# A small audio tower on one core: second half in two pairs of chunks, quartered TensorE products, four new engine orders

## The diff under test

- First attention: the key layer is folded into the query weight (Wk and Wq are multiplied once at the start), and the keys are the normalised tokens plus 1/64, made by GpSimd. The block-diagonal tile `diag` and the doubled tile `twice` are gone.
- Products of one sequence are 64x64 (or 45x64) blocks on a quarter of the array, interleaved over the two row halves and, for a pair of chunks or for scores beside values, over all four quarters.
- Phase encoders: each 128x128 block-diagonal product becomes two 64x64 ones; those of the query and of the key are issued together on the four quarters.
- First layers of the gated experts and second layer of the shared part: 64 rows by 128 columns in fp32, one product per row half, in place of 128 rows (the experts': two fp32r passes). The split and the DMAs of `x4` are gone, as is the hi/lo split ahead of the third centring.
- The phase attention and the gated network run on chunks 0 and 1, then 2 and 3; the first pair is woven into the routed network of chunks 2 and 3.
- The order of every engine is written out, one call per operation; the PSUM plan is a fixed table. ScalarE's tables switch twice each way instead of once. For the first pair, the two gate weights come from a tanh of the gap.

```diff
-    for name, wn in (("q", "Wq"), ("k", "Wk")):
-        mm(ps((n, c)), w(wn), x1[:, c, 0:CW], ...)
+    def query(c):
+        mm(ps(t), Wqk[:, :], x1[:, c, 0:CW], start=True, stop=True)
+    def keys_out(c):
+        pool.tensor_scalar(xk[:, c, :], x1[:, c, 0:CW], 1.0 / D, None, ALU.add)
...
-    products(("s", c), q, diag)          # 8 products 128x64, 90 columns
-    values(("v", c), x1, Wvl[:, :])      # 8 products 128x64, 128 columns
+    def scores_and_values(c):
+        for b in range(CB):
+            for h in range(HALVES):
+                mm(ps(("s", c), half[1 - h])[:, b * TOK:(b + 1) * TOK],
+                   q[half[h], c, b * TOK:b * TOK + D], xk[half[h], c, b * TOK:(b + 1) * TOK])
+            for h in range(HALVES):
+                mm(bank_v[half[h], b * D:(b + 1) * D],
+                   x1[half[h], c, b * TOK:b * TOK + D], Wvl[half[h], half[h]])
...
-    nc.tensor.transpose(bank[...][:, i * P:i * P + P], twice[:, c, g], w("ident"))
+    def turned(c, b):
+        for h in range(HALVES):
+            mm(ps(("pt", c), half[h])[:, b * TOK:(b + 1) * TOK],
+               e[keys[1 - h], c, b * TOK:b * TOK + D], w("ident", D * (1 - h), TOK, keys[1 - h]))
+    def weighed(t, b, flip):
+        for h in range(HALVES):
+            mm(ps(t, half[h])[:, b * TOK:(b + 1) * TOK], v[keys[h ^ flip], c, b, :],
+               pT[keys[h ^ flip], c, b * TOK:(b + 1) * TOK])
...
-    mm(ps(t), w(n[0] + "w1"), x3[:, c, 0:CW])
+    def quads(straight, crossed):
+        for t, weight, x, flip in (straight, crossed):
+            for h in range(HALVES):
+                mm(ps(t, half[h ^ flip]), w(weight, half[h].start, D, half[h]), x[half[h], t[1], 0:CW])
...
-    mm(ps(t), e1s[:, 0, x, :], xs[:, 0, h, c, :], start=True, stop=False)
-    mm(ps(t), e1s[:, 1, x, :], xs[:, 0, h, c, :], start=False, stop=True)
+    def expert_first(c, x):
+        for h in range(HALVES):
+            mm(ps(t), w("eW1", x * P, P, half[h]), x4[half[h], c, 0:CW], start=True, stop=True)
...
-    mm(ps((n, c)), w("sW2", h * P, P), s1[:, c, :])
+    mm(ps((n, c)), w("sW2", h * P, P, half[h]), s1[half[h], c, :])
...
+    # part of TensorE's written order
+    routed_out(2, 3)
+    scores_pair(0)
+    routed(3)
+    hidden(3, 0)
+    hidden(3, 4)
+    hidden(3, 1)
+    hidden(3, 5)
+    retrieve_pair(0)
+    routed_out(3, 0)
+    centre(4, h3, 0)
```

More of the change, by code:

```diff
@@ L301, in audio_tower_kernel, with group @@
         half = [slice(D * h, D * h + D) for h in range(HALVES)]
+        keys = [slice(D * h, D * h + TOK) for h in range(HALVES)]
+        def group(g):
+            return slice(g * GT // 2, (g + 1) * GT // 2)
         block = ctx.enter_context(nc.Block())
@@ L312, in _ @@
             sp.dma_start(W[:, CUT2:PACKW], wpack[:, CUT2:PACKW]).then_inc(w_loaded[2], 16)
[L314 to L325, removed]
+            for c in each:
+                for part, src, ready, count in ((0, xh, xh_ready, c + 1), (1, xl, xl_ready[c], 1)):
+                    sp.wait_ge(ready, count)
+                    for h in range(HALVES):
+                        copies = 2 if part == 0 else 1
+                        sp.dma_start(xs[half[part], 0:copies, h, c, :].bitcast(F32),
+                                     src[half[h], c, :].bitcast(F32).rearrange("p (i n) -> p i n", i=1)
+                                     .broadcast_to([D, copies, CW])).then_inc(split_moved[c], 16)
             for c in each:
@@ new lines, in turn_and_weigh @@
+            def turn_and_weigh(c):
+                pe.wait_ge(p_ready, c + 1)
+                evacuated(pe, ("v", c - 1))
+                evacuated(pe, ("pt", c - 1))
+                claim(pe, ("pt", c))
+                claim(pe, ("pv", c - 1))
+                for b in range(CB):
+                    last_t = turned(c, b)
+                    last_p = weighed(("pv", c - 1), b, 0)
+                last_t.then_inc(full(("pt", c)), 1)
+                last_p.then_inc(full(("pv", c - 1)), 1)
@@ L492, in one_hot_rows, with routed @@
                     last.then_inc(full(t), 1)
+            def routed(c):
+                pe.wait_ge(weights_split, FIRST_SPLIT)
+                pe.wait_ge(split_moved[c], 64)
+                for h in range(HALVES):
+                    evacuated(pe, ("oh", c, h))
             def hidden(c, i):
@@ new lines, in encode_first, with encode_second @@
+            def encode_first(c):
+                evacuated(pe, ("cen3", c))
+                quads((("q1", c), "qw1", x3, 0), (("k1", c), "kw1", x3, 1))
+            def encode_second(c):
+                evacuated(pe, ("q1", c))
+                evacuated(pe, ("k1", c))
+                claim(pe, ("q2", c))
+                claim(pe, ("k2", c))
+                for h in range(HALVES):
+                    last_q = mm(ps(("q2", c), half[h]), w("qw2", D * h, D, half[h]), q1[half[h], c, 0:CW],
+                                start=True, stop=True)
+                for h in range(HALVES):
+                    last_k = mm(ps(("k2", c), half[1 - h]), w("kw2", D * h, D, half[h]), k1[half[h], c, 0:CW],
+                                start=True, stop=True)
+                last_q.then_inc(full(("q2", c)), 1)
+                last_k.then_inc(full(("k2", c)), 1)
@@ new lines, in values_pair @@
+            def values_pair(g):
+                pair = [(2 * g + f, f) for f in range(2)]
+                last = {}
+                for c, _ in pair:
+                    evacuated(pe, ("cen3", c))
+                for c, _ in pair:
+                    claim(pe, ("v3", c))
+                for b in range(CB):
+                    for c, flip in pair:
+                        for h in range(HALVES):
+                            last[c] = mm(bank[plan[("v3", c)][0]][half[h ^ flip], b * D:(b + 1) * D],
+                                         x3[half[h], c, b * TOK:b * TOK + D], w("vw", D * h, D, half[h]),
+                                         start=True, stop=True)
+                for c, _ in pair:
+                    last[c].then_inc(full(("v3", c)), 1)
@@ new lines, in scores_pair @@
+            def scores_pair(g):
+                pair = [(2 * g + f, f) for f in range(2)]
+                last = {}
+                pe.wait_ge(kf_ready, 2 * g + 2)
+                pe.wait_ge(qf_ready, 2 * g + 2)
+                for c, _ in pair:
+                    claim(pe, ("st", c))
+                for b in range(CB):
+                    for c, flip in pair:
+                        for h in range(HALVES):
+                            last[c] = mm(ps(("st", c), half[h ^ flip])[:, b * TOK:(b + 1) * TOK],
+                                         kf[half[h], c, b * TOK:b * TOK + D], qf[half[h], c, b * TOK:(b + 1) * TOK],
+                                         start=True, stop=True)
+                for c, _ in pair:
+                    last[c].then_inc(full(("st", c)), 1)
@@ new lines, in retrieve_pair @@
+            def retrieve_pair(g):
+                pair = [(2 * g + f, f) for f in range(2)]
+                last = {}
+                for c, _ in pair:
+                    evacuated(pe, ("v3", c))
+                    evacuated(pe, ("st", c))
+                for c, _ in pair:
+                    claim(pe, ("ret", c))
+                for b in range(CB):
+                    for c, flip in pair:
+                        last[c] = weighed(("ret", c), b, flip)
+                for c, _ in pair:
+                    last[c].then_inc(full(("ret", c)), 1)
@@ new lines, in gate_logits @@
+            def gate_logits(c):
+                g = c // 2
+                evacuated(pe, ("cen4", c))
+                if c % 2 == 0:
+                    claim(pe, ("gate", g))
+                for i in range(2 * NT):
+                    u, r = i // 2, i % 2
+                    at0 = (c % 2 * NT + u) * HALVES * EX
+                    last = mm(bank[plan[("gate", g)][0]][half[r], at0:at0 + HALVES * EX], x4[:, c, i * TT:i * TT + D],
+                              w("gW"), start=True, stop=True)
+                if c % 2:
+                    last.then_inc(full(("gate", g)), 1)
@@ new lines, in shared_second, with gate_rows @@
+                    mm(ps((n, c)), w("sW2", h * P, P, half[h]), s1[half[h], c, :], start=True, stop=True)\
+                        .then_inc(full((n, c)), 1)
+            def gate_rows(c):
+                pe.wait_ge(weights_split, IDENT_SPLIT)
+                pe.wait_ge(gp_ready[c // 2], 1)
+                t = ("gt", c)
+                claim(pe, t)
+                for u in range(NT):
+                    last = mm(bank[plan[t][0]][:, 2 * u * TT:2 * (u + 1) * TT], gp[:, c, u, :],
+                              ident_r[:, :].rearrange("p (s t) -> p s t", s=2)[:, :, 0:TT], start=True, stop=True)
+                last.then_inc(full(t), 1)
@@ new lines, in expert_first, with expert_second @@
+            def expert_first(c, x):
+                evacuated(pe, ("cen4", c))
+                for h in range(HALVES):
+                    t = ("e1", c, x, h)
```

(363 more changed lines are left out.)

1567 lines of the change are left out of this document (785 added, 782 removed), and 31 rows, old and new, of the table held.

## The computation

```python
h = layernorm(patches @ W.T + b) * gamma + beta           # tokens
# layer 0: attention with a batch norm, then a routed network (best of 32 experts)
x = _layernorm(h)
q, k, v = x @ Wq + bq, x @ Wk + bk, x @ Wv + bv
a = softmax(q @ k.T / 64) @ v @ Wl + bl
h = h + relu(batchnorm(a)) + x
x = _layernorm(h); i = argmax(x @ router_w.T + router_b)
h = h + relu(relu(x @ W1[i] + b1[i]) @ W2[i] + b2[i])
# layer 1: phase attention, then a gated network (best 2 of 4 experts) with a shared part
x = _layernorm(h)
kp, qp = (tanh(tanh(x @ w1.T + b1) @ w2.T + b2) * pi for each of k, q)
mem = cumsum(cos(kp) * (x @ vw.T + vb)), cumsum(sin(kp) * (x @ vw.T + vb))
h = h + sum(mem * (cos(qp), sin(qp))) / sqrt(position * 32)
x = _layernorm(h)
h = h + shared_mlp(x) + sum(top-2 gate weights * expert outputs)
```

## The kernel as it stood

| | us |
|---|---|
| time, median of 3 | 163.1 (162.55 to 163.42) |
| profiled execution: its time | 163.45 |
| profiled execution: span | 161.4 |
| TensorE busy | 149.7 |
| ScalarE busy | 104.6 |
| VectorE busy | 89.5 |
| GpSimd busy | 35.9 |

### One profiled run, no edit

One profiled execution on the slowest core, in us unless ns is written; L12 is line 12 of the kernel. 1 busy time (PEld: TensorE's weight loads), 2 busy tenths in 40 slices (PEclk: granted clock), 3 DMA queues, 4 the chain that ended last, 5 costly groups with the idle time before them and its releaser, 6 DMA issues.

```text
span 161.4 us, 2944 instructions
## 1 busy us (share of the span) xinstructions
PE 149.7 (93%) x1092; PEld 97.8 (61%) x1092; DVE 89.5 (55%) x228; ACT 104.6 (65%) x215; POOL 35.9 (22%) x46
## 2 busy tenths in 40 slices
PE   7999899986998699999999899899899999999992
PEld 7635476775644496658555568765568847466440
DVE  0023654998685988315123179853299754656441
ACT  3066997564569786346249999968979853636250
POOL 8900231446902592202020000002420000000000
PEclk9999999999999999999999999999999999999999
DMA  5993000000001775000000000000663001001011
GB/s 141 447 418 142 0 4 0 0 4 2 2 0 36 184 202 135 0 0 0 0 0 4 0 0 0 4 0 6 140 148 80 0 4 46 0 5 45 0 46 46
DMA packets 4669, 9.24 MB, mean 57 GB/s; under 512 B 688, under 2 KB 3888, under 8 KB 4528
## 3 DMA queue, kind: packets, MB, share of 16 engines
q1 hardware_dynamic: 4512, 8.68, 17.3%
q10 hardware_dynamic: 144, 0.38, 0.7%
HBM read 4.64 MB, written 0.74 MB: 33 GB/s over the span
## 4 chain that ended last, share of the span: by engine, by line
PE 66%; ACT 13%; DVE 12%; issue 4%; SPq 2%; DMA 1%; DVEq 0%
PE bank L625 7%; PE bank L532 6%; ACT lnv L658 5%; ACT rstd L662 4%; PE bank L602 4%; PE bank L354 3%; PE bank L603 3%; PE bank L382 3%; PE bank L642 3%; PE bank L592 3%; PE bank L556 3%; PE bank L498 3%; PE bank L389 3%; PE bank L632 3%; PE bank L408 2%
## 5 line engine op out<-in xcount | busy, mean ns | idle before, releaser
L909 DVE TENSOR_TENSOR x<-bank,rstd 128x360 f32<-128x360 f32 x16 | 8.5, 532 | 16.5 <-ACT rstd L662 16.5
L858 POOL TENSOR_TENSOR q<-x,e 128x360 fp32r<-128x360 f32 x8 | 7.6, 960 | 40.3 <-ACT e L667 40.3
L354 PE MATMUL bank<-sq,W 128*128 128x360 f32 x40 | 15.9, 484 | 0.0
L652 ACT ACTIVATE sq<-bank 128x360 f32<-128x360 f32 x16 | 7.5, 467 | 10.3 <-PE bank L348 8.2
L816 ACT ACTIVATE hid<-bank,W 128x360 f32<-128x360 f32 x18 | 9.4, 575 | 7.2 <-PE bank L603 6.9
L827 ACT ACTIVATE diag<-bank,W 128x360 f32<-128x360 f32 x16 | 9.0, 562 | 7.5 <-PE bank L625 4.4
L658 ACT ACTIVATE lnv<-bank,eps 128x360 f32<-128x360 f32 x20 | 11.2, 559 | 2.4 <-PE bank L354 1.6
L1222 DVE TENSOR_TENSOR pT<-bank,diag 128x360 f32<-128x360 f32 x16 | 7.8, 528 | 7.3 <-PE bank L632 7.3
L498 PE MATMUL bank<-xs,w1s 128*128 128x360 f32 x32 | 10.4, 346 | 1.4 <-DMA xs<-q 1.2
L625 PE MATMUL bank<-hid,W 128*64 128x360 f32 x64 | 11.4, 477 | 0.0
L602 PE MATMUL bank<-xs,e1s 128*128 128x360 f32 x32 | 11.1, 348 | 0.0
(11 more groups left out here) (188 smaller groups left out, 334.9 us busy)
## 6 DMA issues: line engine op xcount, KB each, us to landing
W<-wpack SPq DMA_DIRECT2D x1, 2474.0 KB, 11.3
xs<-e SPq DMA_DIRECT2D x8, 180.0 KB, 3.0
xs<-q SPq DMA_DIRECT2D x16, 90.0 KB, 2.3
X<-xblk SPq DMA_DIRECT2D x3, 368.0 KB, 5.6
xs<-e SPq DMA_DIRECT2D x8, 90.0 KB, 2.2
out<-X SPq DMA_DIRECT2D x4, 180.0 KB, 1.9
W<-wpack SPq DMA_DIRECT2D x1, 451.0 KB, 5.2
X<-xblk ACTq DMA_DIRECT2D x1, 368.0 KB, 4.0
```

Of the source, the lines that this page charges most:

```text
L354: mm(ps(t), w("mean"), sq[:, c, :], start=True, stop=True).then_inc(full(t), 1)
```

## Measured

The kernel now needs 5.7% less time.

The changed kernel takes 153.71 us (median of 5, lowest 153.65) against 163.1 us: the ratio is 0.9434, 95% interval 0.9403 to 0.9465, a gain of 9.4 us. The forecast was 146.5 us with a range of 137 to 157. The profiled execution took 154.9 us with a span of 153.1 us; the median execution had a span of 151.9 us. Ratios compare fast executions alone; one of the five executions of the changed kernel took 158.75 us and counts as slow.

The account below looks back on a forecast made before the run. TensorE was taken to bound the kernel: 149.7 - 11.6 - 2.5 - 5 - 2.5 + 6 = 134 us busy; with 11 us idle, span 145 and time 146.5 us, range 137 to 157.

Parts of the forecast that it names:

- TensorE bounds the kernel; count its work first: Whole kernel: TensorE busy 149.7 of 161.4 us, ScalarE and VectorE two thirds of the span or less, so TensorE's work counts first.
- The experts' first layer saves 11.6 us: Experts' first layer: two fp32r passes of 21.6 us become 32 fp32 products, two at a time, 10 us; saves 11.6.
- The split per-sequence products cost 6 us more: Small per-batch products: about 768 quarter records at 35 ns, 27 us, plus 1 for turning, against about 22; plus 6.
- a sign of a floor: Gate logits with only 8 columns: still 44 ns a record, taken to hint at a least time per record.
- The turning of the probabilities: Attention probabilities: the turning becomes 128 records, counted as 1 us within the added work.
- Encoders 5, shared layer 2.5, key layer 2.5 us: Savings: sixteen phase-encoder products as quarters 5, eight shared second-layer products paired 2.5, first attention's key layer gone 2.5 us.
- 11 us stay idle: TensorE's idle time, 11.7 us before: starting waits, batch norm and tail remain, so 11 us is kept.

## Afterwards

### Why the time fell, and why by 9.4 us and not by 17

**Main cause.** TensorE sets the pace of the changed kernel, and it has less to do: 141.3 us busy against 149.7, with spans of 153.1 and 161.4 us in the profiled executions. The products of one sequence, the phase encoders, the shared second layer and the missing key layer make it shorter. What makes such a saving count is the order, which weaves the phase attention of one pair of chunks into the routed and gated networks of the others, so that ScalarE no longer sets the pace beside the encoders. Two runs bear on this, for the encoders and the shared layer. Put into the kernel before, in its old order, their new form brought 2.3 us (161.0 against 163.4 us, ratio 0.980). Taken out of the changed kernel, it cost 7.4 us between the medians (161.2 against 153.7 us) and 6.4 us between the traces, in the stretch where both ran at full clock. The changed kernel without these shorter products is itself only 2.2 us faster than the kernel before (ratio 0.978; its clock fell too, for 6.8 to 13.7 us), the whole change 9.4 us (0.943). By the ratios, each alone would be worth 3.2 and 3.7 us, with intervals of 1.5 to 1.8 us either way, so that the two parts together give more than their sum is clear from the medians and the traces and less so from the ratios. The changed kernel without the shorter encoders holds the order, the quartered per-sequence products, the folded key layer and the experts' new form together: that the order by itself is what lets the products pay is read from the traces, and no run shows it alone. Nor does a run show what the per-sequence products alone bring in time.

**"TensorE bounds the kernel; count its work first": right for the new kernel, only partly for the old.** TensorE is busy 141.3 of 153.1 us after, and 34.9 of 35 us between 85 and 120 us, with ScalarE at 22.9. In the old order TensorE was busy 19.1 of 20 us in the stretch of the encoders and sines (92 to 112 us), but ScalarE 17.6 as well. With the encoders shortened there, TensorE stood still for 0.95, 0.88 and 0.26 us before the scores (before, 0.60 and 0.26 us), which started 0.1 us behind the end of ScalarE's sine passes. Of the 4 us taken off the encoders 1.9 came through. A busy share of 93% does not say that a microsecond saved is a microsecond gained.

**"The experts' first layer saves 11.6 us": wrong, it saves next to nothing.** This is the term that was most overrated. The prediction added the busy times of two lines, 11.1 and 10.5 us. Their records alternate 0.165 us apart and overlap: summed from the start of each record to that of the next, both lines together take 11.6 us, and the new form takes 11.0. With this part alone put into the kernel before, the time was 164.0 against 163.36 us (ratio 0.9997). Perfetto Trace Analysis in the Trainium skill (Identifying the Most-Contended Engine) says that matmul busy time is not a good measure of how close TensorE is to its limit, because pipelined instructions look smaller in the trace. This trace agrees that busy time is no measure of cost, but here two lines added look larger, 21.6 us for 11.6.

**"The split per-sequence products cost 6 us more": wrong in sign.** The prediction took 35 ns a record, between half of the old time (29 ns) and the 44 ns of the gate logits, which it read as a sign of a floor. Measured are 17 ns where four quarters alternate and 33 ns on two. Summed from the start of each record to that of the next, the 768 records of scores, values and weighted values take 15.0 us, where 384 took 19.5 before. The turning of the probabilities, counted as 1 us more, went from 4.0 to 2.0 us. Together the per-sequence products take 23.5 us before and 17.0 after: 6.5 us less. TensorEngine Tiling (Array Packing) in the Trainium skill (Performance Considerations, Instruction Overhead) gives about 60 cycles for each matmul, which at 2.4 GHz is an estimate of 25 ns. The gate logits with 8 columns, 0.45 to 0.52 us for 12 records or 38 to 43 ns, lie above that; the four quarters with 17 ns lie below, so here the measurement decides.

**"Encoders 5, shared layer 2.5, key layer 2.5 us": nearly right.** By the same sum from start to start they gave 4.3, 1.6 and 2.5 us. In the changed kernel, against the same kernel with full-array products, they are 4.1 us for the encoders and 2.4 us for the shared layer; the 0.7 us that the shared layer lacks against the kernel before fits the changes of array shape that the new order puts around its products.

**Left out: changes of array shape.** A product behind one of another shape costs 0.15 to 0.21 us more (0.80 against 0.60 us for the same 128x128 product). The new order makes 93 such changes instead of 79, 20 more behind the first product of the routed network and 6 fewer ahead of it: 14 more, which at these prices is an estimate of 2 to 3 us. TensorEngine Tiling (Array Packing) in the Trainium skill (Key Properties) says that a change of the tiling mode drains the TensorE; the trace shows a cost at each such change, 0.2 us, which fits.

**Left out: the granted clock.** It was 1.00 throughout before. After, it fell to 0.50 for 10.2 us from 36.9 us on, behind the first attention, whose time on TensorE had become shorter and its products smaller. The first two late centrings took 2.77 instead of 1.48 us. With eight full-array products of no use put into the waits from about 33 to 51 us, the clock stayed at 1.00 and the kernel took 151.6 us: the fall costs the change at least 2.1 us, as the added products also take time in these 151.6 us. It is also the main reason why the first attention ended 3.3 us sooner and the routed network started only 1.5 us sooner: from the first centring to the routed network it took 9.7 us before, 11.4 after, and 9.7 with the added products.

**"11 us stay idle": right**, 153.1 - 141.3 = 11.8 us. To a span of 145 us the prediction then added 1.5 us, where the profile before has 2.05; its own sum gives 147 us.

**The books.** These are sums from start to start, of the two profiled executions. TensorE gained 15.5 us: per-sequence products 6.5, encoders 4.3, key layer 2.5, shared layer 1.6, experts 0.6. It lost 7.1 us in the rest: the routed network's first layer 2.6 and second 1.2, centrings 1.3, the output layers 0.8, variances 0.4, and 0.6 in smaller ones. The difference, 8.4 us, is the fall of TensorE's busy time from 149.7 to 141.3, and the spans fell by 8.3. The measured gain of 9.4 us is larger because the profiled execution of the changed kernel was 1.2 us slower than its median. With the clock held by the added products, the loss in the rest is 2.4 instead of 7.1 us (the routed first layer 1.1, the centrings 0.2). What stays, the routed network above all, is about as much as the changes of shape were estimated at.

So the errors of the prediction cancelled: 11 us too much for the experts and 1.6 for encoders and shared layer on one side, and on the other 12.5 us too little for the per-sequence products; the 7.1 us for clock and shapes, put at nothing, are nearly the whole gap between the forecast 134 us of TensorE's time and the measured 141.3. It forecast 16.6 us of gain, nearly twice the measured one, and the time lay inside the range by luck, for reasons that the sum did not contain. Open is which part of the change brings the clock down.

### What to carry to other kernels

Before two lines' busy times are added, look in the chain whether their records alternate: here the records of two lines overlapped, and only the distance from start to start was a cost (11.6 us, where the busy times add up to 21.6). A shortened product pays in full only where its engine sets the pace (2.3 us in one order, 6.4 to 7.4 in the other), so look at the other engines' busy time in that very stretch, and if one of them is near full, move work of another stage beside it. After a change that makes TensorE's work lighter, read the granted clock first. Where array shapes are mixed, count the changes between them.

### What the runs showed of the hardware

- fp32 products on alternating 64x64 quarters start 17 ns apart (64 records in 1.08 us), each with a weight load of its own; on two quarters 33 ns (32 records in 1.06 us).
- A change of array shape costs 0.15 to 0.21 us in the chain of the changed kernel, where the shapes are 128x128, 128x64, 64x128 and 64x64.
- An fp32r product of 128x128x360 takes 0.165 us and an fp32 one 0.60 us. Two fp32 products on the two row halves of the array together take 0.60 us (16 records, or four such pairs, in 2.42 us, and in 2.62 us behind another shape), so the fp32r high and low pair at 0.33 us costs about as much as one fp32 row half at 0.30 us.
- TensorE's busy time does not tell by itself whether the clock falls. From 20 to 36.9 us the changed kernel shows TensorE 15.2 of 16.9 us busy and then loses its clock. From 34 to 37 us it is busy 1.68 of 3 us, where the kernel before, with larger products, is busy 1.84 of 3 us and keeps its clock. With eight full-array products added in and behind the first attention (16.4 of 16.9 us busy) the clock stayed at 1.00.
